# Attention steps of a four-layer sequence kernel: scores in three single PSUM banks in turn, maxima in two pairs of banks, products behind both

**Profile.** One profiled execution on the slowest core, in us unless ns is written; L12 is line 12 of the kernel. 1 busy time (PEld: TensorE's weight loads), 2 busy tenths in 40 slices (PEclk: granted clock), 3 DMA queues, 4 the chain that ended last, 5 costly groups with the idle time before them and its releaser, 6 DMA issues.

```text
span 1415.0 us, 17939 instructions
## 1 busy us (share of the span) xinstructions
PE 1134.1 (80%) x6538; PEld 738.6 (52%) x6538; DVE 892.4 (63%) x1535; ACT 637.8 (45%) x841; POOL 164.7 (12%) x233
## 2 busy tenths in 40 slices
PE   5348899789978988889888997898889988786552
PEld 4113666357634765376635663476437652674441
DVE  3565576566756675667666676667656764444897
ACT  1327225652466236732565246624663367334220
POOL 1610100010000100010001000100001000100455
PEclk9559999899999998999999999999999999997765
DMA  3940414121420432141323042134304221012421
GB/s 85 261 123 2 92 35 77 72 59 34 109 74 24 69 87 55 42 91 35 77 72 76 17 108 74 30 63 97 85 3 92 61 59 50 17 34 71 148 65 61
DMA packets 57845, 98.56 MB, mean 70 GB/s; under 512 B 9208, under 2 KB 27928, under 8 KB 57504
## 3 DMA queue, kind: packets, MB, share of 16 engines
q1 hardware_dynamic: 56000, 90.08, 25.8%
q0 software_dynamic: 1760, 7.34, 1.8%
HBM read 69.51 MB, written 27.30 MB: 68 GB/s over the span
## 4 chain that ended last, share of the span: by engine, by line
PE 57%; DVE 21%; ACT 8%; DMA 7%; issue 4%; SPq 2%; POOL 0%; POOLq 0%; ACTq 0%; DVEq 0%
PE psum L640 8%; PE psum L741 8%; PE psum L798 7%; PE psum L718 6%; PE psum L598 6%; DVE NM L1255 5%; DMA qk_parts<-QT 5%; PE psum L749 4%; PE psum L628 4%; ACT PR L990 4%; PE psum L804 3%; PE psum L526 2%; PE psum L558 2%; PE psum L783 2%; DVE y L1470 2%
## 5 line engine op out<-in xcount | busy, mean ns | idle before, releaser
L1255 DVE TENSOR_REDUCE NM<-psum 128x2 f32<-128x1024 f32 x256 | 306.9, 1219 | 149.5 <-PE psum L598 149.5
L990 ACT ACTIVATE PR<-psum 128x1024 f32<-128x1024 f32 x256 | 251.4, 1024 | 111.0 <-PE psum L628 87.7
L598 PE MATMUL psum<-KS,QS 48*128 48x512 f32 x512 | 132.2, 513 | 38.2 <-DMA KS<-qk_parts 19.4
L640 PE MATMUL psum<-PR,VA 128*32 128x512 f32 x1024 | 145.5, 642 | 6.6 <-ACT PR L990 6.1
L628 PE MATMUL psum<-QS,KS 50*128 50x512 f32 x512 | 112.0, 469 | 47.1 <-DVE NM L1255 40.3
L598 PEld LDWEIGHTS psum<-KS,QS 48*128 48x128 f32 x512 | 54.2, 203 | 124.3 <-issue 41.1
L1024 ACT ACTIVATE SG<-psum 128x512 f32<-128x512 f32 x64 | 38.1, 595 | 160.8 <-PE psum L749 160.8
L798 PE MATMUL psum<-WUP_high,Hh 128*128 128x512 f32 x256 | 109.3, 427 | 0.0
L798 PE MATMUL psum<-WUP_low,Hh 128*128 128x512 f32 x256 | 103.5, 404 | 0.0
L628 PEld LDWEIGHTS psum<-QS,KS 50*128 50x128 f32 x512 | 49.9, 198 | 98.1 <-DVE NM L1255 66.0
L1561 POOL CAST NMp<-NM 128x16 fp32r<-128x16 f32 x32 | 10.5, 329 | 724.5 <-DVE NM L1255 724.5
(11 more groups left out here) (191 smaller groups left out, 2337.3 us busy)
## 6 DMA issues: line engine op xcount, KB each, us to landing
qk_parts<-QT SPq DMA_DIRECT2D x32, 512.0 KB, 5.0
HW<-in_hyper SPq DMA_DIRECT2D x32, 512.0 KB, 3.8
QS<-qk_parts SPq DMA_DIRECT2D x96, 128.0 KB, 4.3
KS<-qk_parts SPq DMA_DIRECT2D x96, 128.0 KB, 4.1
XA<-in_x SPq DMA_DIRECT2D x8, 512.0 KB, 5.1
X<-in_x SPq DMA_DIRECT2D x8, 512.0 KB, 4.1
mid<-X SPq DMA_DIRECT2D x8, 512.0 KB, 2.7
x<-mid SPq DMA_DIRECT2D x8, 512.0 KB, 5.5
```

The source lines that it names most:

```text
L598: pe.matmul(psum[:, k + e, :], QS[rows, pair, t * P:(t + 1) * P], KS[rows, pair, :], start=True, stop=True, tile_position=(HALF * e, 0)).t ...
L640: mm = pe.matmul(psum[32 * j:32 * j + 32, 3, :], VA[:, kc, G * g + j, :], PR[:, kc % 2, j, :], start=kc == 0, stop=kc == TT - 1, tile_posi ...
L990: act.activation(PR[:, step % 2, 2 * i:2 * i + 2, :], psum[:, k:k + 2, :], ACT.Exp, scale=SOFTMAX_SCALE).then_inc(*exped.up(b, (step, i)))
L1255: dve.tensor_reduce(NM[:, g, t, 2 * i:2 * i + 2], psum[:, k:k + 2, :], AX.X, ALU.max, negate=True).then_inc(*max_reduced.up(b, (pair, t)))
```

**Timings so far.**

- median of three runs: 1412.5 us (1411.77 to 1425.95)
- the profiled execution's own time: 1416.79 us
- its span: 1415.0 us
- busy PE / DVE / ACT: 1134.1 / 892.4 / 637.8 us
- granted TensorE clock, mean: 0.913
- L1255, a reduction of 128x1024 (maxima), x256: mean 1219 ns
- L990, an exponential of 128x1024 from PSUM, x256: mean 1024 ns
- L1024, a SiLU of 128x512 from PSUM, x64: mean 595 ns

**Task.**

```python
q = split(x @ W_q.T)      # split: (b, 512, 256) -> (b, 16 heads, 512, 16)
k = split(x @ W_k.T)
v = split(x @ W_v.T)
attn = jax.nn.softmax(scale * jnp.einsum('bnqd,bnkd->bnqk', q, k), axis=-1)
o = jnp.einsum('bnqk,bnkd->bnqd', attn, v)
o = o.transpose(0, 2, 1, 3).reshape(b, l, dm)
return o @ W_o.T
```

**Modification.** Scores, still four in a step, go one by one through a ring of three single banks, 6, 7 and 2; each has its own wait for a free bank and its own exponential of 128x512 (before: two of 128x1024 per step). The maxima of a step go to (0,1) and (4,5), always. TensorE's order within a step becomes: scores 0 and 1, first maxima, scores 2 and 3, turns, second maxima, products of the step before. The turns at steps 5 and 6, and the last turn and product of the GEGLU of the batch before, get a place in the ring of the scores; the other turns and the norm of the next batch go to banks 0, 4 and 5.

```diff
-    ring = itertools.cycle((0, 4, 6))
+    ring = itertools.cycle((6, 7, 2))
     table = []
     for step in range(HEADS):
-        some = step < HEADS - LEAD
-        score0, unit0 = next(ring), next(ring) if some else None
-        score1, unit1 = next(ring), next(ring) if some else None
-        table.append(((score0, score1), (unit0, unit1) if some else ()))
+        scores = tuple(next(ring) for _ in range(G))
+        table.append((scores, next(ring) if step in BETWEEN else None))
     return table
...
+BETWEEN = (0, 1, 5, 6)
 BANKS = attention_banks()
+MAXIMA_BANKS = (0, 4)
+TURN_BANK, DOWN_BANK = BANKS[0][1], BANKS[1][1]
+GROUP_BANK = (BANKS[6][1], 4, 4, 5)
+ROWS_AT = {5: (2, BANKS[5][1]), 9: (3, 5)}
...
-                return turned(b, kind, th, (2, 2) if kind == "A" else (2 * th, 2 * th + 1))
+                return turned(b, kind, th, (0, 0) if kind == "A" else (2 * th, 2 * th + 1))
...
-                def scores(step, i):
+                def scores(step, j):
                     g, kc = divmod(step, G)
-                    pair, k = GP * g + i, BANKS[step][0][i]
+                    pair, e, k = GP * g + j // 2, j % 2, BANKS[step][0][j]
...
                     bank(k)
-                    bank(k + 1)
-                    for e in range(2):
-                        rows = slice(HALF * e, HALF * e + STACK + 2)
-                        pe.matmul(psum[:, k + e, :], KS[rows, pair, kc * P:(kc + 1) * P], QS[rows, pair, :], start=True,
-                                  stop=True, tile_position=(HALF * e, 0)).then_inc(*scored.up(b, (step, 2 * i + e)))
-                    free[k] = free[k + 1] = exped.at(b, (step, i))
+                    rows = slice(HALF * e, HALF * e + STACK + 2)
+                    pe.matmul(psum[:, k, :], KS[rows, pair, kc * P:(kc + 1) * P], QS[rows, pair, :], start=True,
+                              stop=True, tile_position=(HALF * e, 0)).then_inc(*scored.up(b, (step, j)))
+                    free[k] = exped.at(b, (step, j))
...
                     scores(step, 0)
+                    scores(step, 1)
                     if some:
-                        maxima(b, *next(later), some[0])
-                    scores(step, 1)
+                        maxima(b, *next(later), MAXIMA_BANKS[0])
+                    scores(step, 2)
+                    scores(step, 3)
+                    if kc == 2 and g:
+                        group_turned(g - 1, GROUP_BANK[g - 1])
+                    if step in ROWS_AT:
+                        rows_turned(b, *ROWS_AT[step])
+                    if some:
+                        maxima(b, *next(later), MAXIMA_BANKS[1])
                     if step:
                         products(step - 1)
-                    if kc == 2 and g:
-                        group_turned(g - 1, 2)
-                    if step in ROWS_AT:
-                        rows_turned(b, ROWS_AT[step], 2)
-                    if some:
-                        maxima(b, *next(later), some[1])
                     yield
...
-                def exps(step, i):
-                    if i == 0 and step >= 2:
+                def exps(step, j):
+                    if j == 0 and step >= 2:
                         act.wait_ge(*mixed.at(b, step - 2))
                     if step < 2 and b:
                         t = TT - 2 + step
-                        act.wait_ge(*(q_made.at(b - 1, t) if i == 0 else down_done.at(b - 1, t)))
-                    k = BANKS[step][0][i]
-                    act.wait_ge(*scored.at(b, (step, 2 * i + 1)))
-                    act.activation(PR[:, step % 2, 2 * i:2 * i + 2, :], psum[:, k:k + 2, :], ACT.Exp,
-                                   scale=SOFTMAX_SCALE).then_inc(*exped.up(b, (step, i)))
+                        if j == 0:
+                            act.wait_ge(*q_made.at(b - 1, t))
+                        elif j == 2:
+                            act.wait_ge(*q_turned.at(b - 1, t))
+                        elif j == 3:
+                            act.wait_ge(*down_done.at(b - 1, t))
+                    act.wait_ge(*scored.at(b, (step, j)))
+                    act.activation(PR[:, step % 2, j, :], psum[:, BANKS[step][0][j], :], ACT.Exp,
+                                   scale=SOFTMAX_SCALE).then_inc(*exped.up(b, (step, j)))
```

More of the change, by code:

```diff
@@ L34 @@
 LEAD = 8
-ROWS_AT = {5: 2, 9: 3}
 SOFTMAX_SCALE = 0.25
@@ L417, in cond_seq @@
         scored = signal("scored", pairs(HEADS, G))
-        exped = signal("exped", pairs(HEADS, GP))
+        exped = signal("exped", pairs(HEADS, G))
         mixed = signal("mixed", steps)
@@ L616, in attention @@
             def attention(b):
-                def scores(step, i):
+                def scores(step, j):
                     g, kc = divmod(step, G)
-                    pair, k = GP * g + i, BANKS[step][0][i]
-                    if kc == 0 and i == 0:
+                    pair, e, k = GP * g + j // 2, j % 2, BANKS[step][0][j]
+                    if kc == 0 and j == 0:
                         pe.wait_ge(*stacks_loaded[g // 2].at(b))
@@ L637, in products @@
                         bank(3)
-                    pe.wait_ge(*exped.at(b, (step, GP - 1)))
+                    pe.wait_ge(*exped.at(b, (step, G - 1)))
                     for j in range(G):
@@ L656, in attention @@
                     g, kc = divmod(step, G)
-                    some = BANKS[step][1]
+                    some = step < HEADS - LEAD
                     if step == 0:
@@ L676, in attention @@
                 yield
-                group_turned(NG - 1, 6)
+                group_turned(NG - 1, GROUP_BANK[NG - 1])
                 yield
@@ L766, in turn @@
                 def turn(t):
-                    k = 2 if t == TT - 1 else 4
+                    k = TURN_BANK if t == TT - 1 else 4
                     tb = psum[:, k, :].bitcast(BF16)
@@ L778, in down @@
                 def down(t):
-                    k = 2 if t == TT - 1 else 5
+                    k = DOWN_BANK if t == TT - 1 else 5
                     pe.wait_ge(*qt_made.at(b, t))
@@ L986, in exps @@
                         t = TT - 2 + step
-                        act.wait_ge(*(q_made.at(b - 1, t) if i == 0 else down_done.at(b - 1, t)))
-                    k = BANKS[step][0][i]
-                    act.wait_ge(*scored.at(b, (step, 2 * i + 1)))
-                    act.activation(PR[:, step % 2, 2 * i:2 * i + 2, :], psum[:, k:k + 2, :], ACT.Exp,
-                                   scale=SOFTMAX_SCALE).then_inc(*exped.up(b, (step, i)))
+                        if j == 0:
[7 more added lines that the diff above has]
+                                   scale=SOFTMAX_SCALE).then_inc(*exped.up(b, (step, j)))
                 for step in steps:
-                    exps(step, 0)
-                    exps(step, 1)
+                    for j in range(G):
+                        exps(step, j)
                     if step == G:
@@ L999, in attention @@
                     if step in ROWS_AT:
-                        rows_made_(b, ROWS_AT[step], 2)
+                        rows_made_(b, *ROWS_AT[step])
                     yield
@@ L1043, in turn @@
                     act.activation(QT16[t % 2][:, :, :].rearrange("p f t -> p (f t)"),
-                                   psum[:, 2 if t == TT - 1 else 4, :].bitcast(BF16),
+                                   psum[:, TURN_BANK if t == TT - 1 else 4, :].bitcast(BF16),
                                    ACT.Copy).then_inc(*qt_made.up(b, t))
@@ L1191, in scaled @@
                     bias = None if beta is None else vecs[:, beta * KC + c, b:b + 1]
-                    src = psum[:, 2, 2 * P * c:2 * P * (c + 1)] if kind == "A" else psum[:, 2 * th + c, 0:2 * P]
+                    src = psum[:, 0, 2 * P * c:2 * P * (c + 1)] if kind == "A" else psum[:, 2 * th + c, 0:2 * P]
                     return dve.tensor_scalar(dst, src, g, bias, ALU.mult,
@@ L1285, in attention @@
                     g, kc = divmod(step, G)
-                    some = BANKS[step][1]
+                    some = step < HEADS - LEAD
                     if some:
-                        maxima(b, *next(later), some[0])
+                        maxima(b, *next(later), MAXIMA_BANKS[0])
                     if kc == 2 and g:
-                        group_norm(g - 1, 2)
+                        group_norm(g - 1, GROUP_BANK[g - 1])
                     if some:
-                        maxima(b, *next(later), some[1])
+                        maxima(b, *next(later), MAXIMA_BANKS[1])
                     if kc == 0 and g >= 2:
@@ L1297, in attention @@
                 yield
-                group_norm(NG - 1, 6)
+                group_norm(NG - 1, GROUP_BANK[NG - 1])
                 yield
@@ L1355, in finish @@
                     dve.wait_ge(*down_done.at(b, t))
-                    dve.scalar_tensor_tensor(out=X1[:, t, :], in0=psum[:, 2 if t == TT - 1 else 5, 0:D], scalar=quant[:, t % 2, 2:3],
```

(5 more changed lines are left out.)

**After the run.** Change in run time: +4.5%.

The changed kernel takes 1476.6 us (median of four runs; the kernel before takes 1413.3 us, now with a fourth run). The ratio is 1.0448, with a 95% interval of 1.0403 to 1.0492: it is slower by 4.5%.

A forecast was written before the change was run, and what follows sets the result against it. The score loop through three banks was taken to set the pace: 3.1 us less in steps 2 to 7, 4.1 more later, 0.3 more in the first two, net 1.3 a batch, about 10 over eight: 1423 us, range 1394 to 1448.

The forecast's parts named there:

- The mechanism: Score loop: score 3 waits for exponential 0, products and next score 0 behind it; about 2.5 us, with second maxima 2.75.
- The size of the late loss: Products of step 7 to 15: seven loops 17.5 us, five turns 3.0, end 2.6, together 23.1; 4.1 us more.
- The clock: TensorE's granted clock: the forecast has no term for a change in it.
- The gain in the steps with maxima: Steps 2 to 7: six loops 16.5 us, two turns with bank waits about 1.8; 3.1 us less than before.
- the 21.4 us: Kernel before, products of step 1 to those of step 7: steps of 3.36 us, turns included.
- the net loss: Whole batch: 1.3 us longer, for eight batches about 10 us.
- the two first steps: Start of a batch's attention: they hang on the GEGLU's tail and get perhaps 0.3 us longer.

**Why the prediction was wrong.**

The forecast was 1423 us, with 1394 to 1448, and no clear direction (0.40 for slower); the kernel took 1476.6 us.

- **The mechanism was right.** The forecast named a loop: the change puts four scores of a step into three banks, so score 3 waits for exponential 0 of its own step, and in TensorE's order the products and the next step's score 0 stand behind it. The main cause of the 63 us is this loop in the steps without maxima: with a fourth bank in those steps alone, and everything else as changed, the kernel took 1413.4 us, 0.9987 of the time before. The Trainium skill, Perfetto Trace Analysis, section Optimization Strategy, says that the same gap repeating on the engine that should be saturated can mean that SBUF or PSUM has no room for the next tile; the trace agrees, with a gap of 0.51 us on TensorE ahead of score 3 in a late step.
- **The size of the late loss was wrong.** This is the step of the forecast that failed most. For the late stretch, from the products of step 7 to those of step 15, the loss was put at 4.1 us a batch, and it measured 8.2 us (27.24 for 19.05). The loop was estimated at 2.5 us and is 2.66: 0.49 for the score, 1.00 for the products, 0.47 for the next score, 0.61 for the exponential, and handovers. Over the stretch this makes 24.1 us instead of the 23.1 of the forecast, 1.0 us of the 4.1 that were missing.
- **The clock was left out.** The forecast put it at nothing. The other 3.1 us are two falls to 1.2 GHz in that stretch, in five of the eight batches, with products of 1.94 us where 1.06 is usual; in batches 0 and 1, without falls, it takes 24.14 us. With three unused matmuls put into the wait ahead of score 3, the loop remained at 2.66 us and the falls were gone in the last seven batches (24.17 us in the mean of batches 2 to 6). With the products moved ahead of score 3, TensorE was busy for 21.56 of the 21.90 us of one such stretch, and there was no fall in the last seven batches either. That speaks for the idle time of the loop as their cause. It isn't settled: TensorE stood idle for 3.6 us of the stretch in batch 1 of the changed kernel too, without a fall, and with only the first score's bank changed, four of six batches had none.
- **The gain in the steps with maxima was put too high.** From the products of step 1 to those of step 7 a gain of 3.1 us a batch was forecast, and 1.3 us measured. The loop there takes 2.91 instead of the forecast 2.75 us. And the 21.4 us that the forecast took for the kernel before were read in a batch with a clock fall in that stretch; in four of batches 2 to 6 it took 20.0 us. The step with maxima did come down from 3.36 to 2.91 us as the reductions left the chain; but the last of the six counted steps, which has no maxima before or after, went up from 1.90 to 2.68 us.
- **A wait between two batches was not seen.** The first score of a batch moved from a bank that came free early to bank 6, which ScalarE releases only behind a table load: 0.9 us a batch, shown by the start of the first score, 0.20 us behind the start of the last matmul before it when the ring begins with bank 7, and 1.10 us when it begins with bank 6. The whole stretch between attentions got 2.2 us longer; what made the rest of that stays open.
- **The single exponentials themselves cost little.** With a fourth bank in the late steps, twice as many exponentials of half the size and the new order together cost about 0.5 us a batch there (19.53 for 19.05). The Trainium skill, ScalarE: Activation LUTs, section What ACT_TABLE_LOAD costs, gives an activation 186 ns and 0.833 ns per element, and lets neighbours overlap by 93 ns; by that an estimate for 512 elements is 613 ns alone and 2.17 us for four in a row. The trace agrees for one, with a mean of 603 ns; four in a row take 2.06 us, less than by the page.
- **Moving the products is no remedy.** With the products put ahead of score 3 in the late steps the kernel took 1441.3 us, 1.0205 of the time before. The loop is closed there too, by score 2, which waits for exponential 3 of the step before: 2.60 us. The expectation that this order would free ScalarE was wrong. The late stretch is 5.4 us shorter than in the changed order (21.88 for 27.24), and 3.1 of them are the clock falls that no longer came.

In sum, the net loss was forecast at 1.3 us a batch and measured 8.9: 4.1 us more in the late steps, 1.8 less gained in the steps with maxima, 2.2 between attentions that stood in no term, and 0.5 less in the two first steps.

**What to carry to other kernels.**

Where a ring of buffers has fewer places than a step fills, follow one place round: producer, consumer, release, and all that the producer's in-order queue holds between the release and its next fill. That sum is the pace of the step, however short the busy times are; a long piece of other work behind the waiting producer goes into it in full, and moving that piece by one place may only move the loop. Before a stretch of one batch is taken as the cost, hold it against the same stretch of others, since a clock fall may lie in it, and look at who releases a buffer at its first use too.

**What the runs showed of the hardware.**

In the changed kernel the granted clock of TensorE fell to 1.2 GHz twice in the late steps of five of the eight batches (0.87 and 0.88 in the mean of the two halves in one of them), where TensorE waited 0.51 us ahead of a score in a step of 2.66 us. With a fourth bank, or with unused matmuls in that wait, it was 1.00 throughout the windows shown. In three of the eight batches the same loop ran without a fall. The time of a whole execution also depends on the first batch: its stretch from the products of step 1 to those of step 7 took 19.0 us in one execution, and 28.4 and 29.6 us, at 1.2 GHz throughout, in executions of two kernels that differ from it only from step 8 on. Single exponentials of 128x512 that follow each other start 0.48 us apart in the trace of the changed kernel (four take 2.06 us), and one by itself takes 0.60 us.
